# Low parts of the weights on VectorE instead of GpSimd, and new orders on all engines, in a gated attention and expert layer

**Profiler page.** How to read it: one execution, slowest core, us unless ns; L and a number is a source line. 1 busy time by engine, 2 the same in 40 slices (tenths; PEclk the granted TensorE clock), 3 DMA queues, 4 the chain that set the end, 5 groups by cost and what they waited for, 6 DMA issues and landing times.

```text
span 107.5 us, 2353 instructions; the slowest of 8 cores (103.8 to 107.5 us)
## 1 busy us (share of the span) xinstructions
PE 96.1 (89%) x936; PEld 79.6 (74%) x936; DVE 58.0 (54%) x169; ACT 43.9 (41%) x89; POOL 33.8 (31%) x65
## 2 busy tenths in 40 slices
PE   5947799999999999999899909999999999999940
PEld 2316577677687677887569708999999999999940
DVE  4003640863820607689623990969675266978630
ACT  0400545642767273532576015183470046574200
POOL 6300220995034759900799930000200000000000
PEclk9999999999999999999999999999999999999999
DMA  1999999410000000000000000000000000000031
GB/s 28 156 256 319 337 267 335 125 43 0 0 6 0 0 0 12 0 0 6 0 3 0 6 0 0 0 0 0 0 0 6 0 0 0 0 6 0 26 113 60
DMA packets 5227, 5.67 MB, mean 53 GB/s; under 512 B 864, under 2 KB 4832, under 8 KB 5216
## 3 DMA queue, kind: packets, MB, share of 16 engines
q1 hardware_dynamic: 3984, 4.07, 12.6%
q10 hardware_dynamic: 1232, 1.45, 5.0%
HBM read 5.00 MB, written 0.52 MB: 51 GB/s over the span
## 4 chain that ended last, share of the span: by engine, by line
PE 70%; DVE 15%; DMA 8%; POOL 1%; issue 1%; DVEq 0%; SPq 0%
PE psum L309 22%; PE psum L333 10%; PE psum L319 9%; DMA xin<-in_x 8%; PE psum L359 8%; PE psum L381 5%; PE psum L463 5%; DVE best_of L763 4%; PE psum L364 3%; DVE maxima L717 3%; PE psum L444 2%; PE psum L471 2%; DVE maxima L716 2%; DVE xn L704 2%; PE psum L389 1%; DVE stats L696 1%
## 5 line engine op out<-in xcount | busy, mean ns | idle before, releaser
L716 DVE TENSOR_REDUCE maxima<-psum 128x2 f32<-128x256 f32 x16 | 6.7, 421 | 16.3 <-PE psum L364 16.3
L550 ACT ACTIVATE scratch<-psum 128x768 f32<-128x768 f32 x16 | 12.1, 810 | 6.7 <-PE psum L389 6.7
L891 POOL TENSOR_SCALAR_AFFINE_SELECT scratch<-scratch 128x256 f32<-128x256 f32 x32 | 11.8, 407 | 9.1 <-ACT scratch L550 9.1
L927 POOL TENSOR_TENSOR norm<-norm,minus_half 128x2 f32<-128x2 f32 x4 | 2.8, 695 | 29.0 <-DVE norm L701 29.0
L381 PE MATMUL psum<-q,k 32*128 32x128 f32 (+1 forms) x128 | 10.9, 356 | 0.3
L717 DVE TENSOR_REDUCE maxima<-psum 128x2 f32<-128x512 f32 x16 | 10.9, 682 | 0.0
L381 PEld LDWEIGHTS psum<-q,k 32*128 32x128 f32 x128 | 7.2, 183 | 3.8 <-issue 1.6
L598 ACT ACTIVATE scratch<-psum,bi_sb 128x256 f32<-128x256 f32 x16 | 6.5, 478 | 7.7 <-PE psum L309 6.5
L309 PE MATMUL psum<-aT_hi,wb_hi 128*128 128x256 f32 x32 | 9.3, 291 | 0.0
L309 PE MATMUL psum<-x2T_hi,wi_hi 128*128 128x256 f32 x32 | 9.3, 290 | 0.0
L333 PE MATMUL psum<-w_hi,h_hi 128*128 128x256 f32 x32 | 9.1, 284 | 0.0
(11 more groups left out here) (104 smaller groups left out, 216.8 us busy)
## 6 DMA issues: line engine op xcount, KB each, us to landing
wi_in<-in_wiT SPq DMA_DIRECT2D x2, 512.0 KB, 13.4
w_in<-in_w2T SPq DMA_DIRECT2D x1, 1024.0 KB, 15.3
cin<-in_ctxT SPq DMA_DIRECT2D x2, 256.0 KB, 8.4
xin<-in_x SPq DMA_DIRECT2D x2, 256.0 KB, 9.4
wb_in<-in_bT ACTq DMA_DIRECT2D x1, 512.0 KB, 12.9
out<-x SPq DMA_DIRECT2D x4, 128.0 KB, 1.8
wk<-in_wkT ACTq DMA_DIRECT2D x1, 256.0 KB, 7.8
wv<-in_wvT ACTq DMA_DIRECT2D x1, 256.0 KB, 8.7
```

The lines of the kernel that those rows point to most:

```text
L550: nc.scalar.activation(probs[:, n % PROB_SLOTS, 2 * half:2 * half + 2, :], score_banks(fill)[:, :, 0:EDGE], ACT.Exp, scale=SCALE).then_inc ...
L716: v.tensor_reduce(maxima[n % 2][:, 0, at], ps[:, :, 0:P], AX.X, ALU.max, negate=True)
L891: p_.affine_select(out=blk, in_=blk, pattern=[[0, T], [1, P]], compare_op=ALU.is_ge, fill=0.0, base=0, channel_multiplier=-1).then_inc(mas ...
```

**Old kernel.**

| | before |
|---|---|
| time, median of 3 runs | 110.5 us (109.49 to 110.56) |
| profiled execution, its own time | 109.17 us |
| its span, first to last instruction, slowest core | 107.5 us |
| spans of the 8 cores | 103.8 to 107.5 us |
| TensorE matmul busy | 96.1 us (89%) |
| VectorE busy | 58.0 us (54%) |
| ScalarE busy | 43.9 us (41%) |
| GpSimd busy | 33.8 us (31%) |
| chain that ended last: TensorE, VectorE, DMA | 70%, 15%, 8% of the span |

**Reference program.**

```python
# x, ctx_1024: (16, 256, 256) float32; D = 256, 16 heads of 16, FF = 1024, 8 experts, rank 16, top 2
x = x + tanh(g_xattn[0]) * attention(layernorm(x), ctx_1024, ctx_1024, wq, wk, wv, wo)
x = x + tanh(g_ffn[0]) * ffn(layernorm(x), wi, bi, wo2, bo, lora_A, lora_B, gate_w, gate_b)

def attention(q, k, v, wq, wk, wv, wo):
    xq, xk, xv = (heads(a @ w.T) for a, w in ((q, wq), (k, wk), (v, wv)))
    scores = where(causal, einsum('bhqd,bhkd->bhqk', xq, xk) / sqrt(16), -inf)
    return merge(softmax(scores) @ xv) @ wo.T

def ffn(h, wi, bi, wo, bo, lora_A, lora_B, gate_w, gate_b):
    scores = softmax(h @ gate_w.T + gate_b)
    top_v, top_i = top_k(scores, 2)
    out = 0
    for e in range(8):
        gate = (top_i == e).sum(-1) * top_v.sum(-1)
        inter = h @ wi.T + bi + (h @ lora_A[e].T) @ lora_B[e].T
        out = out + gate[..., None] * (relu(inter) @ wo.T + bo)
    return out
```

**Modification.** All subtractions that make low parts of weights (`ab_low`, `wi_low`, `wb_low`, `w2_low`) move from GpSimd's list to VectorE's; their bodies stay the same but for the engine. GpSimd keeps four casts of `w2` and two of `wb` (`w2_high`, `wb_high`). `STEPS` and the lists of ScalarE and VectorE get new orders, and GpSimd's list only loses the calls. The last down step (`by_tile`) takes its products token tile by token tile instead of chunk by chunk. The query weights are loaded by the sync queue after the first input tiles, and the second batch's context by ScalarE's queue.

```diff
--- before.py
+++ after.py
@@ -49,16 +49,16 @@
 
 
 STEPS = [
-    ("k", 0), ("v", 0, 0), ("xT", 0), ("v", 0, 1), ("q", 0), ("k", 1), ("S", 0), ("xT", 1), ("S", 1), ("mT", 0), ("ST", 0),
-    ("v", 1, 0), ("mT", 1), ("S", 2), ("v", 1, 1), ("S", 3), ("mT", 2), ("ST", 1), ("q", 1), ("ST", 2), ("AV", 0), ("S", 4),
-    ("mT", 3), ("ST", 3), ("AV", 1), ("AV", 2), ("S", 5), ("mT", 4), ("AV", 3), ("ST", 4), ("oT", 0, 0), ("oT", 0, 1),
-    ("S", 6), ("nT", 0), ("mT", 5), ("S", 7), ("wo", 0), ("mT", 6), ("ST", 5), ("mT", 7), ("ST", 6), ("x2T", 0), ("AV", 4),
-    ("ST", 7), ("lga", 0), ("base", 0, 0), ("base", 0, 1), ("AV", 5), ("AV", 6), ("AV", 7), ("aT", 0), ("oT", 1, 0),
-    ("oT", 1, 1), ("base", 0, 2), ("up1", 0, 0), ("up1", 0, 1), ("nT", 1), ("up2", 0, 0), ("up2", 0, 1), ("wo", 1),
-    ("up1", 0, 2), ("base", 0, 3), ("up1", 0, 3), ("up2", 0, 2), ("x2T", 1), ("down", 0, 0), ("up2", 0, 3), ("lga", 1),
-    ("base", 1, 0), ("base", 1, 1), ("down", 0, 1), ("aT", 1), ("base", 1, 2), ("base", 1, 3), ("up1", 1, 0), ("up1", 1, 1),
-    ("up1", 1, 2), ("up2", 1, 0), ("up2", 1, 1), ("up1", 1, 3), ("down", 0, 2), ("up2", 1, 2), ("down", 0, 3), ("up2", 1, 3),
-    ("down", 1, 0), ("down", 1, 1), ("down", 1, 2), ("down", 1, 3),
+    ("k", 0), ("v", 0, 0), ("xT", 0), ("q", 0), ("v", 0, 1), ("S", 0), ("k", 1), ("S", 1), ("mT", 0), ("xT", 1), ("ST", 0),
+    ("mT", 1), ("S", 2), ("q", 1), ("S", 3), ("mT", 2), ("ST", 1), ("AV", 0), ("ST", 2), ("v", 1, 0), ("S", 4), ("mT", 3),
+    ("v", 1, 1), ("S", 5), ("AV", 1), ("ST", 3), ("AV", 2), ("mT", 4), ("S", 6), ("mT", 5), ("AV", 3), ("oT", 0, 0),
+    ("oT", 0, 1), ("ST", 4), ("nT", 0), ("mT", 6), ("S", 7), ("wo", 0), ("ST", 5), ("AV", 4), ("ST", 6), ("mT", 7),
+    ("x2T", 0), ("ST", 7), ("AV", 5), ("base", 0, 0), ("AV", 6), ("lga", 0), ("AV", 7), ("base", 0, 1), ("oT", 1, 0),
+    ("oT", 1, 1), ("aT", 0), ("base", 0, 2), ("nT", 1), ("up1", 0, 0), ("wo", 1), ("up1", 0, 1), ("base", 0, 3),
+    ("up2", 0, 0), ("up1", 0, 2), ("x2T", 1), ("up2", 0, 1), ("up1", 0, 3), ("up2", 0, 2), ("lga", 1), ("up2", 0, 3),
+    ("base", 1, 0), ("base", 1, 1), ("down", 0, 0), ("aT", 1), ("base", 1, 2), ("base", 1, 3), ("up1", 1, 0), ("down", 0, 1),
+    ("up1", 1, 1), ("up1", 1, 2), ("up1", 1, 3), ("up2", 1, 0), ("up2", 1, 1), ("down", 0, 2), ("up2", 1, 2), ("down", 0, 3),
+    ("up2", 1, 3), ("down", 1, 0), ("down", 1, 1), ("down", 1, 2), ("down", 1, 3),
 ]
 
 SINGLE = {("k", 0): 0, ("q", 0): 1, ("oT", 1, 0): 5, ("oT", 1, 1): 7, ("nT", 1): 5, ("wo", 1): 7, ("aT", 0): 6}
@@ -279,9 +279,10 @@
 
         @block.sync
         def _(sp):
-            for b in range(NB):
-                sp.dma_start(cin[:, :, b * SEQ:(b + 1) * SEQ], c_cols[b]).then_inc(c_loaded[b], 16)
-                sp.dma_start(xin[:, T * b:T * (b + 1), :], x_rows[b]).then_inc(x_loaded[b], 16)
+            sp.dma_start(cin[:, :, 0:SEQ], c_cols[0]).then_inc(c_loaded[0], 16)
+            sp.dma_start(xin[:, 0:T, :], x_rows[0]).then_inc(x_loaded[0], 16)
+            sp.dma_start(wq[:], by_rows(wqT)).then_inc(wq_loaded, 16)
+            sp.dma_start(xin[:, T:2 * T, :], x_rows[1]).then_inc(x_loaded[1], 16)
             sp.dma_start(wo[:], by_rows(woT)).then_inc(wo_loaded, 16)
             for i in range(DK):
                 sp.dma_start(wi_in[:, i:i + 1, :], by_rows(wiT[i * P:(i + 1) * P])).then_inc(wi_loaded[i], 16)
@@ -325,15 +326,18 @@
                 if i == 0:
                     for k in range(banks):
                         wait_free(pe, ("result", b, k))
-                for j in range(2):
+
+                by_tile = n == NB * PAIRS - 1
+                parts = [(j, t) for t in range(T) for j in range(2)] if by_tile else [(j, t) for j in range(2) for t in range(T)]
+                for j, t in parts:
                     slot, c = slots_of(n).start + j, 2 * i + j
-                    pe.wait_ge(h_ready, c + 1 + CHUNKS * b)
-                    for t in range(T):
-                        for k, (a, w) in enumerate(((h_hi, 0), (h_hi, 1), (h_lo, 0))):
-                            last = mm(result(b, t), a[:, slot, t * P:(t + 1) * P], w2[w][:, c, :],
-                                      start=(c == 0 and k == 0 and t < banks), stop=True, skip_group_check=True)
-                        if c == CHUNKS - 1 and t + banks >= T:
-                            last.then_inc(full_sem(("result", b, t % banks)), 1)
+                    if t == 0:
+                        pe.wait_ge(h_ready, c + 1 + CHUNKS * b)
+                    for k, (a, w) in enumerate(((h_hi, 0), (h_hi, 1), (h_lo, 0))):
+                        last = mm(result(b, t), a[:, slot, t * P:(t + 1) * P], w2[w][:, c, :],
+                                  start=(c == 0 and k == 0 and t < banks), stop=True, skip_group_check=True)
+                    if c == CHUNKS - 1 and t + banks >= T:
+                        last.then_inc(full_sem(("result", b, t % banks)), 1)
                 if i < PAIRS - 1:
                     last.then_inc(down_done, 1)
 
@@ -612,67 +616,67 @@
 
             act.dma_start(wk[:], by_rows(wkT)).then_inc(wk_loaded, 16)
             act.dma_start(wv[:], by_rows(wvT)).then_inc(wv_loaded, 16)
-            act.dma_start(wq[:], by_rows(wqT)).then_inc(wq_loaded, 16)
+            act.dma_start(cin[:, :, SEQ:2 * SEQ], c_cols[1]).then_inc(c_loaded[1], 16)
             act.dma_start(ab_in[:], by_rows(abT)).then_inc(ab_loaded, 16)
             act.dma_start(wb_in[:], by_rows(bT)).then_inc(wb_loaded, 16)
 
             keys(0, 0)
             keys(0, 1)
             xT_rows(0)
+            queries(0)
             values(0)
-            queries(0)
+            split_ab()
             keys(1, 0)
-            split_ab()
+            keys(1, 1)
+            rows(0)
+            xT_rows(1)
+            exps(0)
             split_wi(0)
+            queries(1)
             split_wi(1)
-            keys(1, 1)
-            xT_rows(1)
-            rows(0)
-            exps(0)
-            values(1)
             rows(1)
-            gate_tanh()
-            split_wi(2)
-            split_wi(3)
+            rows(2)
             exps(1)
-            rows(2)
-            queries(1)
             exps(2)
             sums(0)
             rows(3)
+            values(1)
+            sums(1)
+            split_wi(2)
             exps(3)
-            sums(1)
+            rows(4)
             sums(2)
-            rows(4)
+            split_wi(3)
+            rows(5)
             sums(3)
+            gate_tanh()
             exps(4)
             att_rows(0)
-            rows(5)
             rows(6)
             exps(5)
+            sums(4)
+            exps(6)
             rows(7)
             x2T_hi_rows(0)
-            exps(6)
             exps(7)
-            sums(4)
             sums(5)
             sums(6)
             sums(7)
-            router_exp(0)
             aT_hi_rows(0)
+            att_rows(1)
             relu(0, 0)
             relu(0, 1)
-            att_rows(1)
+            router_exp(0)
+            relu(0, 2)
+            x2T_hi_rows(1)
             h_high(0, 0)
-            relu(0, 2)
             relu(0, 3)
             h_high(0, 1)
-            x2T_hi_rows(1)
+            aT_hi_rows(1)
+            router_exp(1)
             h_high(0, 2)
-            aT_hi_rows(1)
             h_high(0, 3)
             relu(1, 0)
-            router_exp(1)
             relu(1, 1)
             relu(1, 2)
             relu(1, 3)
@@ -819,6 +823,25 @@
                                                  in1=x1[:, T * b + t, :], op0=ALU.mult, op1=ALU.add)
                     ins.then_inc(out_ready, 1)
 
+            def ab_low():
+                dve.wait_ge(ab_hi, 1)
+                v.tensor_tensor(ab[1][:], ab_in[:], ab[0][:], ALU.subtract).then_inc(ab_split, 1)
+
+            def wi_low(i):
+                n, at = i // 2, slice(i % 2 * 512, (i % 2 + 1) * 512)
+                dve.wait_ge(wi_hi, i + 1)
+                v.tensor_tensor(wi[1][:, n, at], wi_in[:, n, at], wi[0][:, n, at], ALU.subtract).then_inc(wi_split, 1)
+
+            def wb_low(i):
+                at = slice(i * 512, (i + 1) * 512)
+                dve.wait_ge(wb_hi, i + 1)
+                v.tensor_tensor(wb[1][:, 0, at], wb_in[:, 0, at], wb[0][:, 0, at], ALU.subtract).then_inc(wb_split, 1)
+
+            def w2_low(i):
+                at = slice(2 * i, 2 * i + 2)
+                dve.wait_ge(w2_hi, i + 1)
+                v.tensor_tensor(w2[1][:, at, :], w2_in[:, at, :], w2[0][:, at, :], ALU.subtract).then_inc(w2_split, 1)
+
             v.memset(zeros[:], 0.0).then_inc(zeros_set, 1)
             for tile in maxima:
                 last = v.memset(tile[:], 0.0)
@@ -837,45 +860,56 @@
             group_max(0)
             group_max(1)
             group_max(2)
+            ab_low()
             group_max(3)
             group_max(4)
             group_max(5)
+            wi_low(0)
+            wi_low(1)
+            wb_low(0)
+            group_max(6)
             divide(0, 0)
             divide(0, 1)
```

(56 more changed lines are left out.)

**Forecast.** TensorE was taken to set the time from about 12 us on. 110.5 - 2.5 (router wait) - 0.4 (end) + 0.2 (attention stage) = 107.8 us, put slightly lower at 107.5 us, range 105.5 to 109.8 us.

**After the run.** Faster: a run takes 4.5% less time than it did.

| | before | after |
|---|---|---|
| time, median of 4 runs each, side by side | 110.53 us | 106.43 us |
| ratio, with its 95% interval | | 0.955 (0.942 to 0.967) |
| profiled execution, its own time | 109.17 us | 105.22 us |
| its span on the slowest core | 107.5 us | 103.5 us |
| span, mean of the 8 cores | 106.1 us | 102.3 us |

The changed kernel is faster by 4.5%. Both medians contain runs in which the cores of one die had a lower clock and took some per cent longer; the ratios and the ranges of times here leave such runs out. VectorE has eleven instructions more, and these take 7.8 us (core 2), but it is busy only 3.6 us longer: an instruction that stands blocked counts as busy, and the router's cast alone stood 3.66 us less.

The account below looks back on a forecast made before the run.

Parts of the forecast that it names:

- The main cause: At the router, a 128x4 cast stood 3.83 us on VectorE, read as shut out by GpSimd's long subtractions.
- The term for that wait, -2.5 us: TensorE's longest wait, for the router's masked low-rank rows, goes once the subtractions leave GpSimd: -2.5 us.
- The term for the end, -0.4 us by tiles: Last down products tile by tile let one update of 0.48 us leave the end: -0.4 us.
- Query weights: "never": Loading query weights sooner brings nothing, as TensorE never waits for them; at the start it waits 2.0 us for key weights.
- The 1.1 us for normalized rows: At the start, TensorE was said to wait 1.1 us for normalized rows.
- The cost of the move, +0.2 us: In the attention stage, reordered short waits and low parts in the way of a maximum or residual cost +0.2 us.
- the 0.69 us forecast: One 128x512 subtraction on VectorE costs about 0.69 us; ten and a smaller one add about 7.3 us, mostly in gaps.
- the slower case (111.8 us): Low parts hold up attention's maxima, the 7.3 us partly paid on the chain: about 111.8 us; slower by over 1%, 0.09.

**Why the prediction was right or wrong.**

**The main cause was the one forecast.** Before, tiny VectorE instructions of the router stood until GpSimd's long weight subtractions beside them were through (a cast of 128x4 for 3.83 us), and TensorE waited 2.2 to 2.5 us for the masked rows on all cores. Holding GpSimd's last three subtractions back by one wait until the router was through, with everything else as before, brought the cast to 0.17 us and the time to 0.971 of before (0.955 to 0.986). The Trainium skill, page "SBUF — State Buffer", section "Who interferes with whom", describes it: VectorE and GpSimd share one pair of ports under an exclusive lock, a cast in its two-port mode contends for it and is blocked for the whole of the other engine's instruction, and an instruction with two SBUF inputs contends with a GpSimd instruction that reads SBUF. The trace agrees for both kinds, the cast and the pair of compares of two SBUF tiles behind it, each ending within 0.04 us of a subtraction's end. Whether this cast ran in the two-port mode, and which ports are meant, no run here shows.

**The term for that wait, -2.5 us, was right per core and too small for the kernel.** The prediction took off 2.5 us, as long as TensorE waited on the core that it had read. With those subtractions held back, the stretch from the first input statistic to the last matmul became 2.4 us shorter on the fastest core (93.07 to 90.71 us). But on three of eight cores the wait was followed by more than 3 us at half the granted clock, worth about 1.7 us (one of them, without a wait for query weights, took 94.99 us for this stretch, and the four cores with neither took 93.1 to 93.4 us); with this and fewer waits for query weights the mean fell by 3.3 us. In ten executions of the kernel before, 44 of 80 cores have a mean clock of 0.985 or less; with the subtractions held back, alone or together with a longer list on VectorE, 3 of 56 have. I had read the slowest core alone, and it had kept its clock.

**The term for the end, -0.4 us by tiles, was wrong in its reason and in its size.** The prediction had the last down products, taken token tile by token tile, hide one update of a tile. With them back in the old order and all else as changed, the end was 2.69 us and not 2.57 us, so they bring 0.12 us. The end fell by 1.25 us, because an 8 KB packet of code had run in front of the last output store and no longer does: 24 memsets of an unused tile on VectorE, with nothing else changed, moved it away and took 1.0 us off the end. I had not looked at the DMA of the last 4 us.

**Query weights: "never" was wrong.** The prediction held that TensorE never waits for them, from the one core that it had read. With the old order of loads TensorE waited for them on three other cores (1.3, 0.8 and 0.6 us), and on 7 of 40 cores over the five traces of kernels with that order; with the new order on none of the 24 in three traces. Waits for key or value weights stand on at least 12 of those 40 and 9 of these 24. The new loads alone were not run, so what they are worth in all stays open. The 1.1 us for normalized rows, which the prediction placed at the start, are two waits: 0.7 us there and 0.4 us at the second layer norm.

**The cost of the move, +0.2 us, was too small, and the new orders were not priced.** The prediction put this on low parts that get in the way of a maximum or a residual. A low part took 0.73 to 0.78 us and not the 0.69 us forecast, all together 7.8 and not 7.3 us. With the low parts on VectorE and the orders and loads of before, the stretch from the first statistic to the last matmul took 91.95 us, against 90.71 us with GpSimd's last three merely held back (least of the cores). Of these 1.2 us, 1.0 us lies at the maxima of groups 6 and 7, the place that the prediction named for a slower outcome. The new orders and loads together give back 0.6 us (91.31 us). Without the move these orders are a loss: with the low parts back on GpSimd TensorE waited 2.4 us for the first causal masks and the fastest run took 111.6 us. The added work never came to the 4 us on the chain that the slower case (111.8 us) needed, as all but some 1.2 us of it filled gaps.

**The sum** took 2.7 us off 110.5 us (107.8, then put slightly lower at 107.5 us), and the ratio says 5.0 us (0.045 x 110.5), which is 105.5 us, the lower bound of the forecast range. So the range held in part by luck: two omitted gains, the clock and the code packet, outweighed a cost that was too small. The mean span fell by less, 3.8 us, because the time is that of the slowest core, and before this was a core with the lower clock in nine of those ten executions: its span was 106.8 to 108.5 us in the ten, and 103.5 us in two of the changed kernel. Two edits of a few lines on the kernel before, the wait on GpSimd and the longer list on VectorE, reached 0.961 (0.943 to 0.979) without the move and without new orders; the whole change has 0.955 (0.942 to 0.967), and the intervals overlap.

**What to carry to other kernels.**

When a tiny VectorE instruction stands for microseconds, put GpSimd's timeline beside it: if both end together, move one of them in time, which may be as good as moving the work to another engine. Read every core before pricing a TensorE wait, since the clock behind it can cost most of it again on some (here 1.7 us behind a wait of 2.2 us). And look at what else the DMA engines carry under the last store.

**What the runs showed of the hardware that I had not expected.**

- The wait works both ways: with the low parts on VectorE, the five of GpSimd's 32 causal masks that met one took 0.85 to 0.90 us, and the median stayed at 0.41 us.
- The engine that is shut out can lose several times running: the cast of 128x4 took 3.83 us on three cores, through three subtractions, and 1.35 us on five, through one, where the pair of compares behind it then took 2.5 us through the other two.
- Behind a wait of 2.2 to 2.6 us at the same place TensorE's granted clock was halved on 3 of 8 cores before and, with the longer list on VectorE, on 4 of 8; the rest kept it. With GpSimd's last subtractions held back one core had it halved behind waits of 0.4 us and less, so the length of one wait doesn't settle it.
- The code of the engines comes in packets over the same DMA engines as the data, at places set by the length of a list: the last 8 KB packet ran 1.5 to 2.1 us before the end in the kernel before and 12.4 to 13.0 us before it with 24 more instructions. The Trainium skill, page "Runtime: NRT & Kernel Launch", section "Instruction fetch mechanics", has the sequencers refill over DMA in blocks of 16 KiB, mostly hidden; here one queue's packets are 8 KB and another's 16 KB, and the one in front of the last store cost 1 us.
